# A vision block with 16 routed experts: three pieces of work reordered on GpSimd, ScalarE and VectorE

### What does this kernel compute?

```python
h = patches(x) @ W.T + b + pos_embd                    # (64, 36, 256)
h = concatenate([cls_tok, h], axis=1)                  # (64, 37, 256)
h = h + attention(layernorm(h), Wq, Wk, Wv, Wo)        # causal, 16 heads
n = layernorm(h)
scores = sigmoid(n @ gate_w.T)                         # (tokens, 16)
s = scores + gate_bias                                 # best 2 of 4 groups, then best 4 experts
y = sum over the 4 chosen e of scores[e] * ((silu(n @ w1[e].T) * (n @ w3[e].T)) @ w2[e].T)
z = (silu(n @ ws1.T) * (n @ ws3.T)) @ ws2.T
out = h + y + z
```

### What does the change do?

In bodies 0 to 6, three reorderings; the last body is left as it is. On GpSimd the key diagonals of pair p+2 are made after the probabilities of pair p are scaled, in place of those of pair p+1 before that. On ScalarE the first norm of iteration b+1 moves ahead of the third pair's exponential, which stood before it with the gate between them. On VectorE the third tile of iteration b+1 is embedded before the low half of the first pair's attended values is made. No instruction is added or removed.

```diff
@@ GpSimd, body(b) @@
                 for p in range(PAIRS):
-                    if b >= 0 and p + 1 < PAIRS:
-                        heads_apart(b, p + 1)
+                    if b >= 0 and p == 0:
+                        heads_apart(b, 1)
                     if b >= 0:
                         normalize(b, p)
+                    if b >= 0 and p + 2 < PAIRS:
+                        heads_apart(b, p + 2)
                     if p == 0 and c >= 0:
                         norm(c, 1, "h2", "x2_ok")
                         result_places(c)
@@ ScalarE, body(b) @@
                 if Q:
                     attended(u)
+                if A:
+                    for t in range(TILES):
+                        norm1(a, t)
+                if Q:
                     exponentials(u + 2)
                 if C:
                     gate(c)
-                if A:
-                    for t in range(TILES):
-                        norm1(a, t)
                 if Q:
                     probabilities(u + 1)
@@ VectorE, body(b) @@
                 if A:
                     embed(a, 1)
+                if A:
+                    embed(a, 2)
                 if Q:
                     attended(u)
-                if A:
-                    embed(a, 2)
-                if Q:
                     off_max(u + 2)
```

More of the change, by code:

```diff
@@ L1066, in body @@
                     embed(a, 1)
-                if Q:
-                    attended(u)
                 if A:
@@ L1071, in body @@
                 if Q:
+                    attended(u)
                     off_max(u + 2)
```

### Where does the old version spend its time?

The page is one execution under the profiler, slowest core; times in us unless marked ns, Lnnn a source line. Parts: engine busy times, 40 slices in busy tenths (PEclk is TensorE's granted clock), DMA queues, the critical chain, the costliest instruction groups (busy, mean ns, idle before and its releaser), DMA issues.

```text
span 565.0 us, 13611 instructions
## 1 busy us (share of the span) xinstructions
PE 472.1 (84%) x4464; PEld 407.6 (72%) x4464; DVE 367.1 (65%) x1052; ACT 252.2 (45%) x575; POOL 303.4 (54%) x349
## 2 busy tenths in 40 slices
PE   3597998897997998988979676978965999999961
PEld 2385877775876867867858465978955999898950
DVE  2635378578578777775877765779523456777672
ACT  1333524434534434354264331543624677766741
POOL 0323434147557478378378654430676667767760
PEclk9899897897997996997988865898987999999995
DMA  9564216117236255163052114863227667997553
GB/s 316 178 207 139 73 44 183 30 63 219 65 90 215 61 143 158 49 208 115 25 170 75 63 50 144 281 191 104 75 95 241 190 192 230 310 290 261 163 147 128
DMA packets 57843, 84.50 MB, mean 150 GB/s; under 512 B 8299, under 2 KB 47087, under 8 KB 57648
## 3 DMA queue, kind: packets, MB, share of 16 engines
q1 hardware_dynamic: 47840, 62.69, 37.2%
q0 software_dynamic: 8368, 20.03, 9.9%
q10 hardware_dynamic: 1568, 0.91, 0.5%
HBM read 43.92 MB, written 41.64 MB: 151 GB/s over the span
## 4 chain that ended last, share of the span: by engine, by line
PE 58%; DVE 20%; issue 8%; DMA 4%; ACT 4%; POOL 2%; SPq 1%; POOLq 0%; DVEq 0%; ACTq 0%
PE mid L1319 10%; PE mid L1302 7%; PE mid L1303 6%; PE mid L1304 6%; PE ps_s L1302 4%; PE ps_pt L1549 3%; PE ps_s L1304 3%; PE ps_s L1303 3%; PE ps_s L1376 3%; PE ps_o L1401 3%; PE mid L1326 2%; PE ps_pt L1387 2%; DVE fr L1203 2%; PE ps_o L1576 2%; DMA arena<-in_below_dram 1%
## 5 line engine op out<-in xcount | busy, mean ns | idle before, releaser
L587 POOL DMA_INDIRECT expert_rows<-arena x89 | 88.4, 993 | 65.4 <-ACT arena L811 47.8
L537 POOL DMA_INDIRECT expert_pages<-arena,dest x96 | 94.8, 988 | 36.5 <-issue 23.8
L502 POOL TENSOR_TENSOR arena<-arena,rinv 101x592 f32<-101x592 f32 x32 | 38.8, 1211 | 95.0 <-DVE rinv L916 95.0
L1319 PE MATMUL mid<-wp_s,arena 128*128 128x256 f32 (+1 forms) x288 | 69.1, 391 | 9.4 <-DMA arena<-in_xT_dram 9.4
L1302 PE MATMUL ps_s<-wexp_h,fr 128*128 (+1 forms) x216 | 66.1, 306 | 4.6 <-DVE fr L1203 3.7
L1319 PEld LDWEIGHTS mid<-wp_s,arena 128*128 128x128 f32 (+1 forms) x288 | 47.2, 170 | 25.1 <-issue 11.6
L1303 PE MATMUL ps_s<-wexp_l,fr 128*128 (+1 forms) x216 | 62.6, 290 | 0.0
L1304 PE MATMUL ps_s<-wexp_h,fr 128*128 (+1 forms) x216 | 62.5, 289 | 0.0
L649 ACT ACTIVATE arena<-arena 101x592 f32<-101x592 f32 x32 | 22.7, 710 | 87.7 <-DVE arena L908 87.7
L1209 DVE TENSOR_TENSOR arena<-arena,ps_s 128x256 f32<-128x256 f32 x54 | 22.5, 418 | 50.7 <-ACT arena L793 50.1
L1302 PE MATMUL mid<-w_h,fr 128*37 128x256 f32 (+2 forms) x176 | 51.8, 295 | 2.5 <-DVE fr L922 2.5
(11 more groups left out here) (179 smaller groups left out, 1214.2 us busy)
## 6 DMA issues: line engine op xcount, KB each, us to landing
arena<-expert_pages SPq DMA_DIRECT2D x89, 136.0 KB, 2.9
arena<-expert_rows SPq DMA_DIRECT2D x18, 512.0 KB, 4.5
expert_pages<-zero_s SPq DMA_DIRECT2D x6, 1224.0 KB, 9.4
arena<-in_wexp_dram SPq DMA_DIRECT2D x17, 384.0 KB, 3.2
arena<-in_xT_dram SPq DMA_DIRECT2D x7, 888.0 KB, 6.0
arena<-normed_rows SPq DMA_DIRECT2D x18, 128.0 KB, 3.3
out_dram<-arena SPq DMA_DIRECT2D x18, 128.0 KB
residual_rows<-arena SPq DMA_DIRECT2D x16, 128.0 KB, 1.7
```

The lines of the kernel that those rows point to most:

```text
L502: pool.tensor_tensor(probs(u), probs(u), rinv[0:SPAN, u % 2, :, None].to_broadcast([SPAN, HEADS, N]), ALU.mult).then_inc(S["s_norm"], 1)
L537: pool.indirect_dma_start(out=pages, out_offset=bass.IndirectOffsetOnAxis(ap=dest[0:ROWS[t], i % 2, t, k:k + 1], axis=0), in_=xrow[0:ROWS[ ...
L587: pool.indirect_dma_start(out=yk, out_offset=bass.IndirectOffsetOnAxis(ap=homes_i[:, q:q + 1], axis=0), in_=ystage[:, q % YRING], in_offse ...
L1319: m = pe.matmul(bank("patch", i, t)[0:ROWS[t], 0:D], x_s[:, c, tile(t)], wp_s[:, c], start=(c == 0), stop=(c == PC - 1))
```

### How fast was the old version?

| what | value |
|---|---|
| time, median of 3 runs | 569.04 us (567.34 to 569.78) |
| profiled execution, its own time | 566.94 us |
| span of the profile | 565.0 us |
| TensorE matmul busy | 472.1 us (84%) |
| TensorE weight load busy | 407.6 us (72%) |
| VectorE busy | 367.1 us (65%) |
| GpSimd busy | 303.4 us (54%) |
| ScalarE busy | 252.2 us (45%) |
| chain that ended last, by engine | PE 58%, DVE 20%, issue 8%, DMA 4%, ACT 4%, POOL 2% |

### What happened to the run time?

Change in run time: +1.3%.

| | before | after |
|---|---|---|
| time, median of 4 runs | 569.08 us (567.34 to 569.78) | 575.94 us (574.89 to 577.60) |
| ratio to before, 95% interval | | 1.0128 (1.0091 to 1.0165) |
| span of the profile | 565.0 us | 575.0 us |
| PE busy | 472.1 us | 475.5 us |
| DVE busy | 367.1 us | 367.3 us |

The kernel is 1.3% slower with the same instructions. The busy times of VectorE and ScalarE are nearly the same and TensorE's is 3.4 us longer, so the larger part of the difference is waiting.

A forecast was written before the change was run, and what follows sets the result against it. TensorE's queue was taken to set the pace, fed through short handovers from other engines. 569.0 us plus 7 for six bodies with a gate, minus 1.5 for the one without, gave about 575 us, range 564 to 588.

The forecast's parts named there:

- VectorE's queue: Routing through fourth maximum behind the gate, about 0.2 us slack: the fourth exponential comes some 2.0 us later.
- The removed wait: TensorE before the fourth scores: its 2.14 us wait for GpSimd's key diagonals goes, as they are made two pairs ahead.
- What that is worth: Removing TensorE's wait before the fourth scores, taken alone: worth up to 2.1 us a body.
- The late gate: ScalarE: first norm (1.59 us) and exponential (0.71) run ahead of the gate, which begins 2.2 us later, at about 213.6.
- The norm's shift: Third embedding goes ahead, but GpSimd makes one more diagonal before each norm: the shift comes only about 0.2 us earlier.
- The bank: Fourth product of queries and keys takes the first's bank: 0.8 us slack, so the body ends 1.2 us later.
- The lower clock: A new 2 us idle stretch may lower TensorE's clock there and cost more; no size given.
- The end of the body: Each of six bodies with a gate ends 2.0 - 0.8 = 1.2 us later, +7 us together.
- The way to the other side: VectorE catches up and TensorE keeps 1.6 us of the wait in six bodies: 559 us; faster given 0.2.
- the body without a gate: The one body without a gate gains perhaps 1.5 us.

### Why was the prediction right?

**The cause.** The kernel became slower because the first norm's three activations and an exponential now run on ScalarE ahead of the gate. In the body shown above, which begins at 202.71 us, that makes the gate (the 0.19 us exponential from which VectorE's routing starts) 1.71 us later, VectorE's queue late behind it, and TensorE wait 2.24 us for a PSUM bank, whose earlier product ScalarE has not yet read out; with the gate alone moved to the front the kernel took 566.35 us instead of 575.94, and with the late gate kept but the bank read out ahead of the late exponential 560.28 us. 575 us were predicted by this same path, from the gate to the bank; three of its sizes were off, in both directions, so part of the nearness is luck.

**The removed wait: right.** The prediction took the 2.14 us ahead of the fourth scores to be a wait for GpSimd's key diagonals, and said that it would go. It went: 10.7 us in five bodies became none, and the fourth scores start 2.07 us earlier in the body.

**What that is worth: right as a bound, far from it in fact.** "Up to 2.1 us a body" was said of this part alone. With the first norm put back behind the gate, and the parts on GpSimd and VectorE kept, the kernel took 562.20 us, a body with a gate gained only 0.73 us, and TensorE waited 1.47 us at the bank instead. TensorE's queue sets the pace only as far as VectorE's keeps up.

**The late gate: right in kind, too large.** The gate was to start 2.2 us later; it started 1.71 us later. The norm's shift was to come 0.2 us earlier and came 0.54 us earlier, because the norm's moments came sooner and because one of GpSimd's small steps of the norm took 0.25 us instead of 0.50. The norm and the exponential ahead of the gate were put at 1.6 + 0.7 us (which with a start at 211.3 gives 2.3, not 2.2); they delayed it by 2.09, as each starts some 0.1 us before the one ahead of it ends.

**VectorE's queue: the lateness was mis-sized.** The fourth exponential was to come 2.0 us later; it came 1.22 us later. Beside the smaller start, about 0.2 us were slack ahead of the split of the turned tokens (`turned1`), as foreseen, and 0.2 us came back in a place that the prediction left out: VectorE's expert split took 0.95 us instead of 1.17, as GpSimd no longer made a diagonal beside it.

**The bank: the right place, but its slack was read in a single body.** Queries, keys and values go round three banks, so the fourth product needs the first read out. The slack there was put at 0.8 us. In the body shown, 1.23 us of lateness made the product 0.54 us late, so 0.7 us were slack. Over the six bodies with a gate it was between 0.0 and 1.3 us, because before the change TensorE reached the fourth product at different times. In the kernel before, the granted clock was 0.50 until 22.7 us into the body shown (from 198.95 us), through the first of these products; in the body from 159.62 us it was back at 1.00 after 21.1 us, and the fourth product came at 23.61 instead of 24.28 us, as soon after the start of the read-out as it does after the change (0.45 and 0.44 us):

```profile
182.78 0.70 ACT L634 ACTIVATE arena<-mid 128x296 f32<-128x296 f32 x2
...
183.23 0.41 PE L1302 MATMUL mid<-fr,w_h 128*128 128x296 f32 x1
```

There 1.24 us of lateness made the product 1.23 us late. The product's mean lateness over the six bodies is 0.87 us.

**The lower clock: it came in three of the six bodies.** The prediction said that a lower TensorE clock after the new wait would cost more, and gave it no place in its sum. The mean clock of a body, 0.87 to 0.92 after and 0.87 to 0.91 before, hides it: in three bodies of the changed kernel the clock fell to half for some 3 us around the end of the wait or just behind it, before the change in one. Two bodies alike up to the fourth product, one with the fall and one without, lasted 41.65 and 40.61 us. In the two bodies in which it fell only after the change, 2.6 us were lost between the fourth product and the third attended values. Why the clock fell behind some of these waits of about 2.2 us and not behind others is not shown.

**The end of the body: not the sum that was written down.** The six bodies became 8.40 us longer: 5.21 us are there at the fourth product, 2.6 are the two bodies with the lower clock, and 0.6 the rest. In the body shown it ended 0.91 us later where the product was 0.54 late; of the difference 0.27 arises in the routing's last steps on VectorE, which stand between the third attended values and the next body's projection. So the lateness of the fourth exponential was put too high (2.0 us, measured 1.2 to 1.3 in five of the six bodies and 2.2 in one), the slack was not one number, and the clock's cost was left out; the three errors nearly cancel. 1.2 us a body were predicted, 1.40 measured over the six, and the body without a gate gained 1.85 us where 1.5 were predicted.

**The way to the other side** was that VectorE catches up. It does not: from the gate to the fourth maximum it has hardly an idle moment in a body, and in the kernel with the read-outs moved ahead the fourth maximum comes at the same 22.95 us of the body as in the changed kernel.

### What carries over to other kernels?

Before moving work ahead on one queue, list what it pushes back and follow that to the next shared thing, here from a 0.19 us gate through another engine's full queue and an in-order queue of evictions to a PSUM bank. The length of a wait is not its worth: 2.14 us removed gave 0.73 a body, as the read-outs behind the fourth exponential, close behind, then set the pace. Read such a slack in several bodies: it was between 0.0 and 1.3 us here. In a queue that evicts PSUM banks, an instruction that waits for a slow engine belongs behind the evictions that are ready: that move, made in the changed kernel (560.28 us), turned the 1.3% loss into a gain of 1.5%.

### What did the runs show of the hardware?

VectorE and GpSimd stretch each other, and this made 0.76 us of the 2.14 us wait that the change removed. The timeline of the kernel before:

```profile
214.97 1.17 DVE L1040 TENSOR_TENSOR wexp_l<-arena,wexp_h 128x768 fp32r<-128x768 f32 x1
```

GpSimd's diagonal, from 215.23, took 1.45 us beside this split of expert weights and 0.69 or 0.70 us at the three other places of the body; the split took 1.17 beside the diagonal and 0.95 in the changed kernel, without it. In the kernel with ScalarE's part of the change alone (583.86 us) the same diagonal started at the same place of the body and the split came later: the diagonal took 0.69 us, with nothing changed on GpSimd. TensorE's wait for it was 0.71 us instead of 2.14 there; the diagonal ended 0.78 us earlier in the body, and TensorE came to the wait 0.65 us later. The Trainium skill, "SBUF — State Buffer", section "Who interferes with whom", says that a VectorE instruction with two inputs in SBUF contends with a GpSimd instruction that reads SBUF. The trace agrees, for the split has two such inputs. The Trainium skill, "SBUF — State Buffer", section "Summary: rules for kernel authors", says that the second of the two to issue is blocked until the first finishes. By that the diagonal would end, as an estimate, at 214.97 + 0.95 + 0.69 = 216.61; it ended at 216.68, but the first was stretched as well, by 0.22 us.

A step at the end of the routing, in the body of after that begins at 202.71:

```profile
234.29 1.20 DVE L1012 CAST paged<-number 128x16 f32<-128x16 int32 x1
234.75 0.70 POOL L494 TENSOR_TENSOR arena<-arena,qmask_s 128x296 f32<-128x296 f32 x1
```

This cast is of 16 columns, took 0.17 us in the body before, and ended here within 0.05 us of GpSimd's diagonal. In the body before, two other steps of the routing were long at this place, and the second again ended within 0.05 us of the diagonal (229.49 + 0.69):

```profile
229.11 0.52 DVE L1003 TENSOR_SCALAR number<-number 128x16 int32<-128x16 int32 x1
...
229.66 0.56 DVE L1005 TENSOR_TENSOR more<-number,paged 128x16 f32<-128x16 int32 x1
```

In the body of after each of these took 0.17 us, so the routing's last steps took 5.24 us instead of 4.97 in all. Which of GpSimd's instructions they waited for was not tried.
